# A conditioned hyperbolic attention layer on one core: fp16 casts to ScalarE for the first batch, the conditioning bias as one-row matmuls, x loaded first

## The chip, the cores and the metric

One core of one Trainium2 chip runs the whole layer in one launch. The metric is device time in microseconds (us). The kernel before took 407.9 us, the median of three runs (406.4 to 408.12). One further execution was profiled: 406.31 us, of which its trace spans 404.1 us.

## The reference

x is (2, 1024, 256): two sequences ("batches") of 1024 tokens. A conditioning vector per batch gives six rows of 256 numbers. logmap0 and expmap0 scale a row by a function of its norm.

```python
ada = t_emb @ w_ada + b_ada                      # (2, 1, 1536)
sh_msa, sc_msa, g_msa, sh_mlp, sc_mlp, g_mlp = split(ada, 6)
xm = expmap0(layer_norm(logmap0(x)) * (1 + sc_msa) + sh_msa)
q, k, v = (to_heads(plin(xm, w, b)) for w, b in (w_q, w_k, w_v))   # 16 heads of 16
attn = softmax(logmap0(q) @ logmap0(k).T / 4)
attn_out = plin(from_heads(expmap0(attn @ logmap0(v))), w_o, b_o)
x1 = mobius_add(x, expmap0(g_msa * logmap0(attn_out)))
xm = expmap0(layer_norm(logmap0(x1)) * (1 + sc_mlp) + sh_mlp)
ff = plin(plin(xm, w_f1, b_f1), w_f2, b_f2)
out = x + mobius_add(x1, expmap0(g_mlp * logmap0(ff)))
```

plin(x, w, b) is expmap0(logmap0(x) @ w + b).

## The kernel before, in words

**Tiles.** The 2048 tokens are 16 tiles of 128 rows, 8 a batch. Up to the scores they go in eight chunks n of two tiles; chunks 0 to 3 are the first batch. For each chunk, VectorE (DVE) makes the modulated rows u; TensorE (PE) turns them (`uT.n`) and multiplies by the projection weights: `za.n` (queries and keys of the first tile), `zv.n` (values of both), `zb.n` (queries and keys of the second). DVE evicts each with a row factor and the bias. `split.n`: ScalarE (ACT) squares the rows, DVE adds them up by head and derives the head factors in some ten small steps.

**parts.** `parts.n` (around L1248) scales queries and keys by these factors (one multiply) and writes each number as a high fp16 part and a low one: DVE casts both tiles (L1254), subtracts (two instructions), and makes three copies (L1258 to L1261), so that one fp16 product carries four part products. GpSimd (POOL) meanwhile multiplies the values of the same chunk (`parts.n` in its list). SP then issues four transposing DMAs to `kT` and `qT`.

**Attention.** 256 units (8 groups of four heads and 512 queries, 8 key tiles each, two units a key tile). Unit n is a pair of score matmuls into one of three score buffers in PSUM and an exponential on ACT (`exp`, L702, 128x1024). After two units, `sums` (L889, written `|` in the lists) multiplies the exponentials by the values. The first 16 units need key tiles 0 to 3, units 16 to 23 tiles 4 and 5, units 24 to 31 tiles 6 and 7. The exponentials of every fourth key tile go to the buffer `w_sb`, so that its rows in the trace mark units 6 and 7, 14 and 15, 22 and 23 and so on.

**Conditioning.** `ada.0` to `ada.5` are (128x512) products, of which 0 to 2 are batch 0. Only `ada.0` gets its bias as a matmul with one row (L790); to the others POOL adds a copy of the bias that a DMA has spread over 128 partitions (`mods_ready`). `foldT`, `foldF`, `foldP`, `foldB` multiply the two feed-forward weight matrices and biases together once.

**The rest of the layer.** For each of four query blocks (512 rows): `heads` (turn and divide the sums), `y` (output projection), `gy`, `mid_sq`, `x1`, `u2T`, `ffG`, `ffF`, `end_y`, `end_sq`, `end_tanh`, store. The row statistics go through small steps on POOL for blocks 0 to 2 (`mid`, `end`, `end_norm`). The last block (`last_unit`) comes when the exponentials are over.

**Order.** Each engine executes one list in order: `PE_AT` and `ACT_AT` say which jobs stand at HEAD and which after a given unit, `DVE_ORDER`, `POOL_ORDER` and `SP_ORDER` are plain lists. An engine waits at a job until what the job needs is there, and everything behind it in its list waits too. `x_norm.1` and `x_rstd.1` are the row statistics of the second batch. `take` and `drained` are waits for a PSUM bank to be filled and evicted.

```python
piece = [(0, 2), (2, 4), (4, 6), (6, 8), (8, 12), (12, 16)]   # x by tiles; 0, 2, 4, 5 on SP, 1 and 3 on ACT
load_x(0); dma(cond); load_x(2); dma(w_ada) x3; dma(w_qkv); dma(w_f1); dma(w_f2); load_x(4); load_x(5)   # SP
```

Of the kernel before, what the change touches and what calls it, by code (L numbers as in the profile page):

```python
# [1503 lines left out]
```

## Time and profile before

| | |
|---|---|
| runs | 406.4, 407.9, 408.12 us |
| profiled execution | 406.31 us |
| its span in the trace | 404.1 us, 6381 instructions |
| PE busy | 336.8 us (83%) |
| DVE busy | 315.1 us (78%) |
| ACT busy | 288.6 us (71%) |
| POOL busy | 82.6 us (20%) |
| chain that ended last | PE 37%, DVE 33%, ACT 16%, issue 8%, DMA 3% |

The profile's 40 slices of 10.1 us each, the busy share in tenths:

```
PE   0799999699999999999988998999998899803750
DVE  3889999983694987998797939777748857779696
ACT  1163346699999978988999899979999969140231
POOL 2032208222101004103405040232140242200001
PEclk 9999999899999999999999999999999999955975
```

Times count from the start of the span. The stretch up to about 92 us is the first batch's preparation, with the first 24 units inside it; then come the units up to 345 us; then the last query block.

### The profile page before, as it was taken

The page shows a single profiled execution, that of the slowest core. Times are in us where ns is not written, and L with a number is a line of the kernel's source. Part 1 is how long each engine was busy: PE and PEld are TensorE (multiplying, and loading weights), DVE is VectorE, ACT ScalarE, POOL GpSimd, SP SyncE. Part 2 cuts the span into 40 slices and gives each one's busy share as a digit, 9 for nine tenths or more (in the row PEclk, how much of TensorE's full clock was granted, in tenths as well). Part 3 has the DMA queues.
Part 4 walks back from the last instruction along what each step waited for, and adds up shares of the span by engine and source line. Part 5 has one row for each costly group of instructions (what it writes and reads, how often), then busy time and mean ns, then how long its engine had stood idle before and what let it go on. Part 6 is the DMA issues. An engine that isn't in the chain of part 4 may idle for free.

```text
span 404.1 us, 6381 instructions
## 1 busy us (share of the span) xinstructions
PE 336.8 (83%) x2094; PEld 127.8 (32%) x2094; DVE 315.1 (78%) x1074; ACT 288.6 (71%) x408; POOL 82.6 (20%) x208
## 2 busy tenths in 40 slices
PE   0799999699999999999998988999998899803750
PEld 0256755022323143133512311441411261401440
DVE  3889999983694987998797939777748857779696
ACT  1163346699999978988999899979999969140231
POOL 2032208222101004103405040232140242200001
PEclk9999999899999999999999999999999999955975
DMA  7950550551041140240000600000100000000001
GB/s 280 392 199 2 104 104 3 104 83 22 2 79 27 25 82 1 28 79 0 2 2 0 157 1 2 0 2 0 54 3 0 1 2 2 30 22 1 0 0 53
DMA packets 37920, 19.67 MB, mean 49 GB/s; under 512 B 34560, under 2 KB 34816, under 8 KB 37632
## 3 DMA queue, kind: packets, MB, share of 16 engines
q1 hardware_dynamic: 36736, 16.78, 17.0%
q10 hardware_dynamic: 1152, 2.49, 1.7%
q8 instruction: 16, 0.26, 0.3%
q14 instruction: 16, 0.13, 0.1%
HBM read 8.79 MB, written 2.10 MB: 27 GB/s over the span
## 4 chain that ended last, share of the span: by engine, by line
PE 37%; DVE 33%; ACT 16%; issue 8%; DMA 3%; SPq 1%; DVEq 0%; ACTq 0%
PE acc_ps L889 12%; ACT probs L702 10%; PE sc_ps L873 7%; PE sc_ps L765 6%; PE acc_ps L765 6%; DVE small L1435 5%; DVE small L1427 3%; ACT w_sb L702 3%; DVE proj L1435 3%; DVE parts L1427 3%; DVE small L1232 2%; DVE proj L1427 2%; DVE parts L1254 2%; PE sc_ps L780 2%; DMA x_sb<-in_x 2%
## 5 line engine op out<-in xcount | busy, mean ns | idle before, releaser
L702 ACT ACTIVATE probs<-sc_ps 128x1024 f32<-128x1024 f32 x192 | 183.6, 1042 | 12.9 <-PE sc_ps L873 11.8
L873 PE MATMUL sc_ps<-qT,kT 64*128 64x512 f16 x512 | 84.2, 384 | 16.3 <-ACT probs L702 11.2
L889 PE MATMUL acc_ps<-probs,v 128*17 128x512 f32 x768 | 97.2, 598 | 0.1
L702 ACT ACTIVATE w_sb<-sc_ps 128x1024 f32<-128x1024 f32 x64 | 63.6, 1043 | 8.8 <-PE sc_ps L873 8.8
L873 PEld LDWEIGHTS sc_ps<-qT,kT 64*128 64x128 f16 x512 | 20.0, 93 | 126.9 <-ACT probs L702 84.4
L1427 POOL TENSOR_TENSOR small<-small 128x4 f32<-128x4 f32 (+2 forms) x113 | 44.7, 405 | 51.6 <-DVE small L1427 31.9
L1431 POOL TENSOR_SCALAR small<-small 128x4 f32<-128x4 f32 (+3 forms) x40 | 10.4, 260 | 168.0 <-ACT proj L650 72.5
L889 PE MATMUL acc_ps<-w_sb,v 128*17 128x512 f32 x256 | 34.5, 612 | 0.0
L1435 DVE SCALAR_TENSOR_TENSOR small<-small 128x4 f32<-128x4 f32 (+3 forms) x156 | 29.8, 194 | 4.9
L889 PEld LDWEIGHTS acc_ps<-probs,v 128*17 128x17 f32 x768 | 15.6, 96 | 37.6 <-issue 28.7
L765 PE MATMUL acc_ps<-wqkv_sb,proj 128*128 128x512 f32 (+1 forms) x64 | 24.6, 522 | 1.1 <-DVE proj L1205 0.9
L780 PE MATMUL sc_ps<-qT,kT 128*128 128x512 f16 x34 | 9.8, 456 | 18.2 <-DVE lay L1435 18.2
L1427 DVE TENSOR_TENSOR small<-small 128x4 f32<-128x4 f32 (+2 forms) x128 | 21.0, 175 | 3.4
L765 PE MATMUL sc_ps<-wqkv_sb,proj 128*128 128x256 f32 (+1 forms) x64 | 21.5, 470 | 0.0
L1279 DVE STREAM_TRANSPOSE attn<-acc_ps 128x512 f32<-128x512 f32 x16 | 11.4, 712 | 11.7 <-PE acc_ps L889 11.7
L1435 DVE SCALAR_TENSOR_TENSOR proj<-acc_ps,small,bqkv_sb 128x512 f32<-128x512 f32 (+1 forms) x16 | 9.9, 642 | 11.8 <-POOL small L1432 7.7
L1427 POOL TENSOR_TENSOR v<-proj,small 128x256 f32<-128x256 f32 x8 | 9.7, 1228 | 37.3 <-DVE small L1435 37.3
L693 ACT ACTIVATE lay<-proj 128x768 f32<-128x768 f32 x8 | 6.5, 838 | 14.1 <-DVE proj L1435 14.1
L765 PEld LDWEIGHTS acc_ps<-wqkv_sb,proj 128*128 128x128 f32 x64 | 11.5, 190 | 11.9 <-issue 10.0
L933 DVE CUSTOM_DVE_ANT_0 mods<-qT 128x256 f32<-128x256 f32 x36 | 14.3, 422 | 0.8 <-DVE small L933 0.2
L765 PEld LDWEIGHTS sc_ps<-wqkv_sb,proj 128*128 128x128 f32 x64 | 11.6, 189 | 7.1 <-issue 4.2
L650 ACT ACTIVATE qT<-lay 128x256 f32<-128x256 f32 x16 | 6.5, 423 | 10.1 <-DVE lay L1435 10.1
(162 smaller groups left out, 485.3 us busy)
## 6 DMA issues: line engine op xcount, KB each, us to landing
qT<-in_w_ada SPq DMA_DIRECT2D x3, 512.0 KB, 10.9
out_x<-lay SPq DMA_DIRECT2D x3, 512.0 KB, 2.6
attn<-in_w_f SPq DMA_DIRECT2D x1, 1024.0 KB, 15.5
w_sb<-in_w_f SPq DMA_DIRECT2D x1, 1024.0 KB, 17.6
x_sb<-in_x SPq DMA_DIRECT2D x2, 512.0 KB, 19.3
...
```

Source lines behind the costliest of these rows:

```text
L702: act.activation(probs_at[kt % RING][:, 2 * (n % 2):2 * (n % 2) + 2], sc_ps[:, SLOT[n]], ACT.Exp, scale=1.0 / math.sqrt(HD)).then_inc(prob ...
L765: mm = pe.matmul(o, lhs(k), rhs(k), start=(k == 0), stop=(k == KD - 1))
L780: pe.matmul(bank, kT[:, B - 1, 0, 0:P], qT[:, B - 1, 0, 0:QW], start=True, stop=True)
L873: mm = pe.matmul(sc_ps[:, SLOT[n], j], kT[rows, b, 2 * hg + n % 2, P * kt:P * (kt + 1)], qT[rows, b, 2 * hg + n % 2, QW * qh:QW * (qh + 1) ...
L889: mm = pe.matmul(acc_ps[32 * j:32 * j + HD + 1, g % 2], v1[:, TB * b + kt, HG * hg + j], probs_at[n % RING][:, j], start=(kt == 0), stop=( ...
L933: return dve.tensor_tensor_reduce(junk, a, a, 1.0, 0.0, ALU.mult, ALU.add, total)
L1232: link(dve.tensor_reduce(ss[:, 3 * H * t:3 * H * (t + 1)], sqs[n][:, t].rearrange("p (h e) -> p h e", e=HD), AX_X, ALU.add))
L1254: his.append(mark(dve.tensor_copy(hi_parts[:, t], z_rows[:, t])))
L1279: dve.transpose(by_query, acc_ps[:, n % 2]).then_inc(bank_free[n % 2], 1)
L1427: return self.eng.tensor_tensor(o, a, b, op)
L1431: return self.eng.tensor_scalar(o, a, s1, None, op1)
L1435: return self.eng.scalar_tensor_tensor(o, a, s, b, op1, op2)
```

## The change

The four edits, and the lists that were written anew around them:

- **Casts.** For chunks 0 to 3, ACT makes the two casts to the high fp16 part and one of the three copies (`k_parts[:, :, 3]`). DVE multiplies, waits for each cast, subtracts, and makes the other two copies. SP's key transposes wait for ACT's copy as well.
- **Bias.** All six `ada` products get the bias as a one-row matmul; b_ada is loaded as one row on one partition (6 KB) instead of 128 copies (768 KB). POOL's five additions go; who waited for them waits for ACT's eviction.
- **Start.** The vector `cond` is loaded behind x on ACT's queue and not between the x pieces on SP's; PE multiplies the identity 40 times (fp16, 128x256) before `ada.0`.
- **End.** The last sums of the last block are all DVE's, two tiles and two tiles; POOL did two of the four.
- **Lists.** `ada.3` stands before `uT.0` and `ada.2` no longer between `uT.0` and `za.0`; `ada.5` moves from the head to unit 12; on ACT `foldP.0` moves from unit 1 to the head, before `split.2`; on DVE `x_norm.1` moves before `split.3`; `kT.7` goes before `qT.6`. In later units jobs stand some units elsewhere, for instance `y.2` at 141 (137), `y.4` at 203 (198), `u2T.4` to `ffF.5` all at 241 (236, 238, 240).

```diff
-BUSY_BEFORE_Y, BUSY_BEFORE_U2T = 10, 24
+BUSY_BEFORE_Y, BUSY_BEFORE_U2T, BUSY_BEFORE_ADA = 10, 24, 40
+CASTS_ON_ACT = 4
@@ PE_AT
-    HEAD: "ada.0 ada.1 uT.0 ada.2 za.0 zv.0 zb.0 uT.1 foldT.0 ada.3 foldT.1 ada.4 foldT.2 foldT.3 za.1 zv.1"
-        " zb.1 foldF.0 uT.2 ada.5 za.2 zv.2 zb.2 uT.3 foldP.0",
-    1: "foldF.1", 4: "za.3", 5: "zv.3", 7: "zb.3", 9: "| |", 11: "|", 12: "|", 13: "|", 16: "| |", 19: "| |",
+    HEAD: "ada.0 ada.1 ada.2 ada.3 uT.0 za.0 zv.0 zb.0 ada.4 foldT.0 foldT.1 uT.1 foldT.2 foldT.3 za.1 zv.1"
+        " zb.1 uT.2 foldF.0 za.2 zv.2 zb.2 uT.3 foldP.0",
+    1: "foldF.1", 4: "za.3 zv.3", 6: "zb.3", 7: "|", 10: "|", 11: "|", 12: "ada.5", 14: "| |", 18: "|",
...
@@ ACT_AT
-    HEAD: "ada.0 ada.1 u_first.0 uT.0 ada.2 u_rest.0 split.0 uT.1 foldT.0 foldT.1 ada.3 ada.4 foldT.2 foldT.3"
-        " split.1 foldF.0 uT.2 ada.5 uT.3 split.2",
-    1: "foldP.0 foldF.1", 7: "split.3", 22: "foldB.0", 32: "u_sq.4", 35: "split.4", 51: "u_sq.5", 56: "split.5",
+    HEAD: "ada.0 ada.1 ada.2 u_first.0 uT.0 u_rest.0 ada.3 split.0 ada.4 foldT.0 foldT.1 foldT.2 foldT.3 uT.1"
+        " parts.0 split.1 uT.2 parts.1 foldF.0 uT.3 foldP.0 split.2",
+    1: "foldF.1", 4: "parts.2", 11: "split.3", 12: "ada.5", 18: "parts.3", 21: "foldB.0", 34: "u_sq.4",
...
@@ DVE_ORDER
-    " x_stats.1 zb.2 split.2 parts.2 za.3 zv.3 zb.3 split.3 parts.3 x_norm.1 u.4 uT.4 heads.0 za.4 zv.4"
+    " x_stats.1 zb.2 split.2 parts.2 za.3 zv.3 zb.3 x_norm.1 split.3 parts.3 u.4 uT.4 heads.0 heads.1 za.4"
...
-        bada_sb = k_later[:, TB * D:TB * D + 6 * D]
+        bada_sb = k_later[0:1, TB * D:TB * D + 6 * D]
@@ block.sync
             load_x(0)
-            sp.dma_start(cond_sb, cond_t).then_inc(ld_cond, 16)
             load_x(2)
...
                     sp.wait_ge(parts_ready, n // CH + 1)
+                    if kind == "kT" and n < CH * CASTS_ON_ACT:
+                        sp.wait_ge(k_hi_ready, n // CH + 1)
@@ block.gpsimd
-                elif kind == "last_unit":
-                    for t in range(2):
-                        pool.wait_ge(gx_ready, t + 1)
-                        pool.wait_ge(ax_ready, UT + t + 1)
-                        work.add(u2[:, t], u2[:, t], y_sb[:, t]).then_inc(out_added, 1)
-                elif kind == "ada" and n > 0:
-                    drained(pool, kind, n)
-                    pair = mods[:, n // 3, 2 * (n % 3):2 * (n % 3) + 2].rearrange("p m d -> p (m d)")
-                    work.add(pair, pair, bada_sb[:, 512 * (n % 3):512 * (n % 3 + 1)]).then_inc(mods_ready, 1)
@@ block.scalar
-            act.dma_start(bada_sb, b_ada.partition_broadcast(P)).then_inc(ld_bada, 16)
+            act.dma_start(cond_sb, cond_t).then_inc(ld_cond, 16)
+            act.dma_start(bada_sb, b_ada.rearrange("(o n) -> o n", o=1)).then_inc(ld_bada, 16)
...
+                elif kind == "parts" and n < CASTS_ON_ACT:
+                    act.wait_ge(scaled_ready, n + 1)
+                    if n:
+                        turned(act, n - 1)
+                    for t in range(CH):
+                        act.activation(hi_parts[:, t], z_rows[:, t], ACT.Copy).then_inc(hi_ready, 1)
+                    act.wait_ge(hi_ready, CH * (n + 1))
+                    act.activation(k_parts[:, :, 3], k_parts[:, :, 0], ACT.Copy).then_inc(k_hi_ready, 1)
@@ block.tensor
+                    bank, filled = take(kind, n)
                     if n == 0:
+                        pe.wait_ge(consts, 1)
+                        for _ in range(BUSY_BEFORE_ADA):
+                            pe.matmul(bank[:, 0:D], identf[:].bitcast(F16)[:, 0:P], identf[:].bitcast(F16), start=True,
+                                      stop=True)
                         pe.wait_ge(ld_cond, 16)
                         pe.wait_ge(bias_ready, 3)
...
-                    if n == 0:
-                        pe.matmul(bank, one[0:1].to_broadcast([1, P]), bada_sb[0:1, part], start=True, stop=False)
+                    pe.matmul(bank, one[0:1].to_broadcast([1, P]), bada_sb[0:1, part], start=True, stop=False)
@@ last_unit, DVE
-                for t in range(2, UT):
-                    dve.wait_ge(gx_ready, t + 1)
-                    dve.wait_ge(ax_ready, UT + t + 1)
-                    ins = tt(u2[:, t], u2[:, t], y_sb[:, t], ALU.add)
...
+                for half in range(2):
+                    tiles = (2 * half, 2 * half + 1)
+                    for t in tiles:
+                        stt(u2[:, t], gz[:, t], b_[:, t:t + 1], x_sb[:, UT * n + t], ALU.mult, ALU.add
+                            ).then_inc(gx_ready, 1)
+                    for t in tiles:
+                        dve.wait_ge(gx_ready, t + 1)
+                        dve.wait_ge(ax_ready, UT + t + 1)
+                        tt(u2[:, t], u2[:, t], y_sb[:, t], ALU.add).then_inc(out_added, 1)
@@ parts, DVE
+                    if n < CASTS_ON_ACT:
+                        scaled.then_inc(scaled_ready, 1)
+                        for t in range(CH):
+                            dve.wait_ge(hi_ready, CH * n + t + 1)
+                            mark(tt(lo_parts[:, t], z_rows[:, t], hi_parts[:, t], ALU.subtract))
+                        after(work.count)
```

## Rows read from the trace of the kernel before

**Rows 1.** Busy us (instructions) by stretch: length, PE, PEld, DVE, ACT, POOL; clock, DMA, GB/s.
```profile
100.00:150.00 50.00, 48.09 (x317) 15.55 (x315) 37.24 (x90) 44.83 (x56) 2.39 (x6) 1.00 0.22 43
```

**Rows 2.** Timeline 0 to 24 us: start, length, engine, line, tiles, [idle before <-releaser].
```profile
8.44 1.41 DVE L998 BATCH_NORM_STATS2 small<-x_sb 128x6 f32<-128x256 f32 x4 [2.03 <-DMA x_sb<-in_x]
8.79 1.69 POOL L602 TENSOR_SCALAR kT<-kT 128x256 f32<-128x256 f32 x2 [7.28 <-DMA kT<-in_b_ada]
...
10.62 2.04 PE L790 MATMUL sc_ps<-kT,small 1*128 1x512 f32 x2 [10.62 <-POOL kT L602]
...
19.22 0.88 DVE L1435 SCALAR_TENSOR_TENSOR kT<-x_sb,small,mods 128x256 f32<-128x256 f32 x2 [0.54 <-DVE small L1427]
...
20.94 0.66 PE L773 MATMUL acc_ps<-identf,kT 128*128 128x128 f32 x4 [2.76 <-DVE kT L1435]
...
21.43 1.88 PE L794 MATMUL sc_ps<-qT,small 128*128 128x512 f32 x4
...
21.64 0.60 ACT L656 ACTIVATE proj<-acc_ps 128x512 f32<-128x512 f32 x1 [0.20 <-PE acc_ps L773]
```

**Rows 3.** Timeline 34 to 39 us, `parts.0`.
```profile
34.68 1.22 DVE L1427 TENSOR_TENSOR proj<-proj,small 128x1024 f32<-128x1024 f32 x1
34.73 2.41 POOL L1427 TENSOR_TENSOR v<-proj,small 128x256 f32<-128x256 f32 x2 [6.26 <-DVE small L1435]
...
35.94 1.49 DVE L1254 CAST parts<-proj 128x512 f16<-128x512 f32 x2
...
37.35 1.28 DVE L1427 TENSOR_TENSOR parts<-proj,parts 128x512 f16<-128x512 f32 x2
```

**Rows 4.** Chain that ended last (start, length, what): casts of chunk 4, and `u2T.4`, `u2T.5`.
```profile
113.11 0.76 DVE parts L1254 x2
...
320.65 1.02 PE sc_ps L773 x8
```

**Rows 5.** Timeline 56 to 76 us, first units, `parts.2`, `split.3`.
```profile
56.83 0.61 PE L873 MATMUL sc_ps<-qT,kT 64*128 64x512 f16 x4 [0.97 <-DMA qT<-parts]
...
57.27 0.84 ACT L693 ACTIVATE lay<-proj 128x768 f32<-128x768 f32 x1 [1.90 <-DVE proj L1435]
...
62.58 1.23 DVE L1427 TENSOR_TENSOR proj<-proj,small 128x1024 f32<-128x1024 f32 x1
...
62.91 0.38 ACT L676 ACTIVATE fg<-acc_ps 128x256 f32<-128x256 f32 x1 [1.46 <-PE acc_ps L817]
...
63.35 3.79 ACT L702 ACTIVATE probs<-sc_ps 128x1024 f32<-128x1024 f32 x4
...
65.01 7.49 POOL L1427 TENSOR_TENSOR mods<-mods,kT 128x512 f32<-128x512 f32 x5
65.25 3.43 DVE L1427 TENSOR_TENSOR parts<-proj,parts 128x512 f16<-128x512 f32 x2
...
71.29 1.36 DVE L1261 COPY parts<-parts 128x512 f16<-128x512 f16 x1
...
74.12 1.58 ACT L693 ACTIVATE lay<-proj 128x768 f32<-128x768 f32 x2 [4.00 <-DVE proj L1435]
```

**Rows 6.** Timeline 85 to 92 us: first and last step of `x_norm.1`; unit 23.
```profile
85.03 0.36 DVE L1427 TENSOR_TENSOR small<-small 128x8 f32<-128x8 f32 x2
...
90.49 0.17 DVE L1427 TENSOR_TENSOR small<-small 128x8 f32<-128x8 f32 x1
...
91.47 1.06 ACT L702 ACTIVATE w_sb<-sc_ps 128x1024 f32<-128x1024 f32 x1
```

**Rows 7.** Timeline 342 to 400 us: end of the units, and the last sums.
```profile
342.74 0.48 POOL L1427 TENSOR_TENSOR small<-small 128x4 f32<-128x4 f32 x2
...
344.89 0.21 ACT L747 ACTIVATE small<-small 128x4 f32<-128x4 f32 x1
...
346.04 2.33 PE L780 MATMUL sc_ps<-qT,kT 128*128 128x512 f16 x10
...
398.37 2.61 DVE L1435 SCALAR_TENSOR_TENSOR lay<-lay,small,x_sb 128x256 f32<-128x256 f32 x4
```

More of the change, by code:

```diff
@@ L226 @@
 IN_SPARE = frozenset(words(
-    "ada.0 ada.1 ada.3 ada.4 ada.5 ffF.1 ffF.2 ffF.4 ffG.2 ffG.4 foldB.0 foldF.1 foldT.2 uT.0 uT.1 uT.4"
-    " uT.5 uT.6 uT.7 y.0 y.4 za.0 za.2 za.3 za.4 za.5 za.6 za.7 zb.0 zb.5 zb.6 zv.0 zv.1"))
+    "ada.0 ada.2 ada.3 ada.5 ffF.0 ffF.1 ffF.2 ffG.4 ffG.7 foldF.1 u2T.4 u2T.7 uT.0 uT.3 uT.4 uT.5 uT.6"
+    " uT.7 y.0 y.2 y.4 za.1 za.3 za.4 za.5 za.6 za.7 zb.1 zb.2 zb.4 zb.6 zv.1"))
 def bank_plan():
@@ L401, in build @@
         consts = sem("consts")
-        bias_ready, mods_ready = sem("bias_ready"), sem("mods_ready")
+        bias_ready = sem("bias_ready")
         bank_full = [sem(f"bank{i}_full") for i in range(8)]
@@ L430, in build @@
         heads_ready = sem("heads_ready")
+        scaled_ready, hi_ready, k_hi_ready = sem("scaled_ready"), sem("hi_ready"), sem("k_hi_ready")
         dots_ready = sem("dots_ready")
@@ L572, in _ @@
             for kind, n in JOBS["sp"]:
-                if kind in ("kT", "qT"):
+                if kind == "kT" or kind == "qT" and n >= QUERIES_ON_ACT:
                     sp.wait_ge(parts_ready, n // CH + 1)
+                    if kind == "kT" and n < CH * CASTS_ON_ACT:
+                        sp.wait_ge(k_hi_ready, n // CH + 1)
                     b, cols_ = n // TB, slice(P * (n % TB), P * (n % TB + 1))
@@ L693, in _ @@
                         act.activation(sqs[n][:, t], z[:, t], ACT.Square).then_inc(zsq_ready, 1)
+                elif kind == "parts" and n < CASTS_ON_ACT:
[6 more added lines that the diff above has]
+                    act.activation(k_parts[:, :, 3], k_parts[:, :, 0], ACT.Copy).then_inc(k_hi_ready, 1)
+                elif kind == "qT" and n < QUERIES_ON_ACT:
+                    act.wait_ge(parts_ready, n // CH + 1)
+                    act.dma_start_transpose(qT[:, n // TB, :, P * (n % TB):P * (n % TB + 1)], q_rows[:, n % CH]
+                                            ).then_inc(qT_ready[n], 16)
                 elif kind == "exp":
@@ L794, in _ @@
                         mm = pe.matmul(bank, cond_sb[:, k, n // 3:n // 3 + 1].to_broadcast([P, P]), ada_sb[:, k, part],
-                                       start=(k == 0 and n > 0), stop=(k == KD - 1))
+                                       start=False, stop=(k == KD - 1))
                     mm.then_inc(filled, 1)
@@ L1166, in last_unit @@
                 mobius_ab(2 * n + 2)
-                for t in range(UT):
-                    stt(u2[:, t], gz[:, t], b_[:, t:t + 1], x_sb[:, UT * n + t], ALU.mult, ALU.add
-                        ).then_inc(gx_ready, 1)
-                for t in range(2, UT):
-                    dve.wait_ge(gx_ready, t + 1)
-                    dve.wait_ge(ax_ready, UT + t + 1)
-                    ins = tt(u2[:, t], u2[:, t], y_sb[:, t], ALU.add)
-                    if t < UT - 1:
-                        mark(ins)
-                ins.then_inc(out_ready, 1)
+                for half in range(2):
[7 more added lines that the diff above has]
+                        tt(u2[:, t], u2[:, t], y_sb[:, t], ALU.add).then_inc(out_added, 1)
             x_stats(0)
@@ L1192, in _ @@
                     if tiles.start in (0, TB):
-                        if b:
-                            dve.wait_ge(mods_ready, 3 * b)
-                        else:
-                            drained(dve, "ada", 0)
+                        drained(dve, "ada", 3 * b)
                     if tiles.start in (0, TB):
@@ L1250, in _ @@
                     pair = z[:, :, 0:2 * D].rearrange("p t (h e) -> p t h e", e=HD)
-                    link(tt(pair, pair, f[:, :, 0:2 * H].unsqueeze(3).to_broadcast([P, CH, 2 * H, HD]), ALU.mult))
-                    his = []
-                    for t in range(CH):
-                        his.append(mark(dve.tensor_copy(hi_parts[:, t], z_rows[:, t])))
-                    for t in range(CH):
-                        after(his[t])
-                        mark(tt(lo_parts[:, t], z_rows[:, t], hi_parts[:, t], ALU.subtract))
-                    mark(dve.tensor_copy(k_parts[:, :, 3], k_parts[:, :, 0]))
-                    after(work.count - 1)
+                    scaled = tt(pair, pair, f[:, :, 0:2 * H].unsqueeze(3).to_broadcast([P, CH, 2 * H, HD]), ALU.mult)
+                    if n < CASTS_ON_ACT:
[4 more added lines that the diff above has]
+                        after(work.count)
+                    else:
+                        link(scaled)
+                        his = []
+                        for t in range(CH):
+                            his.append(mark(dve.tensor_copy(hi_parts[:, t], z_rows[:, t])))
+                        for t in range(CH):
+                            after(his[t])
+                            mark(tt(lo_parts[:, t], z_rows[:, t], hi_parts[:, t], ALU.subtract))
+                        mark(dve.tensor_copy(k_parts[:, :, 3], k_parts[:, :, 0]))
+                        after(work.count - 1)
                     mark(dve.tensor_copy(q_parts[:, :, 2:4], q_parts[:, :, 0:2]))
@@ L1308, in _ @@
                     if UT * n % TB == 0:
-                        dve.wait_ge(mods_ready, 3 * b + 1)
+                        drained(dve, "ada", 3 * b + 1)
                     tt(x1, y_sb, mods[:, b, G1].unsqueeze(1).to_broadcast([P, UT, D]), ALU.mult).then_inc(gy_ready, 1)
@@ L1341, in _ @@
                     if UT * n % TB == 0:
-                        dve.wait_ge(mods_ready, 3 * (UT * n // TB) + 2)
+                        drained(dve, "ada", 3 * (UT * n // TB) + 2)
                     for t in range(UT):
```

8 lines of the change are left out of this document (4 added, 4 removed), and 52 rows, old and new, of tables (ACT_AT, DVE_ORDER, PE_AT, POOL_ORDER).

## The prediction, made before the changed kernel ran

> **What bounds the kernel now.** I read the page's 40 slices first, then the table of busy time by stretches, the chain of waits for the first 100 us, and the timelines of four engines where the change works. After 100 us the units run with PE busy for 48.1 of 50 us and ACT for 44.8, while DVE has 12.8 us to spare [rows 1]: PE and ACT hold each other up there. From unit 23, which ends at 92.5, to the last exponential at 344.9 [rows 6, 7] a unit takes (344.9 - 92.5) / 232 = 1.09 us. Nothing in the change lightens this stretch, so the question is how early unit 23 comes, and whether the lead survives.
>
> Before that, the chain belongs to DVE in the first batch's preparation. Three things are to be seen. The start waits 2.03 us for x, and PE's first product waits for POOL's work on the bias, which waited 7.28 us for its DMA [rows 2]. In `parts.0` the casts take 1.49 us beside POOL's multiplication, in chunk 4 without POOL 0.76 [rows 3, 4]. In `parts.2` POOL adds the conditioning bias for 7.49 us, the two subtractions take 3.43 us instead of 1.28, a copy takes 1.36, and DVE is done at 72.65 instead of some 5.4 us earlier; ACT meanwhile stands 4.00 us before `split.3`, with the exponentials queued behind it [rows 3, 5].
>
> **The change, part by part.**
>
> *x first.* The spread bias (768 KB) leaves ACT's queue and `cond` no longer precedes a piece of x. The gain lies between 0 and the whole idle 2.03; I take 1.9, since the transfer that goes is three times as large as the piece waited for. The first u rows then start at 17.3 instead of 19.22 and the first two tiles are done at 19.0 [rows 2].
>
> *Conditioning.* Each `ada` is now a one-row product and two others, six PE instructions. At the start of the work a 512-column instruction took 1.02 us after PE had stood idle, in `ada.2` 0.47: the lower (1.2 GHz) and the upper level of its clock [rows 2]. The 40 identity products are to bring the upper one. Such a row is absent; ten fp16 products of 512 columns took 2.33 us, so 256 columns cost 0.12, and double at the lower level: 40 take 4.7 to 9.3, from 1.5 us on, and hide in the wait. The bias row needs POOL's 1.69 us [rows 2] after a shorter transfer; `ada.0` can start between 8 and 10.6 (today's time), I take 9.0. Four `ada` in front of `uT.0` cost 4 x 6 x 0.43 to 0.47 = 10.4 to 11.3, so `uT.0` starts at 19.4 (19.0 to 21.9) against 20.94: -1.5. Behind it, `za.0` waited for `ada.2` (1.88); now it waits for the eviction, 0.66 + 0.60 + 0.1 from `uT.0`'s start [rows 2], which is some 0.9 earlier. Sum at the first projection: **-2.4** (-3.1 to +0.1). The five new one-row products are 5 x 0.94 = 4.7 us of PE; three stand in the wait for x, `ada.4` and `ada.5` use a stretch where `foldF` filled PE.
>
> *Casts.* No row shows an ACT cast of this shape. ACT's 128x512 copy took 0.60 and 128x768 0.84 [rows 2, 5]; I take 0.6. DVE's 1.49 (0.76 without POOL) becomes a wait of 0.65 for the first cast, with the second beside the subtraction, and the third copy is hidden behind DVE's subtractions. The gain is 0.9 a chunk if the subtraction runs free, below nothing (-0.1) if it queues behind POOL's whole multiplication, as the 3.43 us row allows. I take 0.5, in the middle, for chunks 0 and 1: **-3.4** at the end of `parts.1`. The first score pair comes at 53.4 instead of 56.83 [rows 5], PE's own list ending there at about the same time.
>
> The Trainium skill (SBUF — State Buffer, Who interferes with whom) says that a DVE instruction with two SBUF inputs and a GpSimd instruction that reads SBUF exclude each other for a whole instruction. This speaks against the change: POOL's two value products would start when the multiplication ends and hold up the first subtraction. By it the gain is 0.4 instead of 0.9; the term of 0.5 stands without it.
>
> *ACT's list.* `foldP.0` with its square (0.60 and, as an exponential of the same shape, 1.06 [rows 2, 6]) moves in front of `split.2`: +1.7. The second square of `split.2`, at 57.27, comes at 57.3 - 3.4 + 1.7 = 55.6, and DVE's multiplication for `parts.2`, at 62.58 [rows 5], 5.3 us behind that: 60.9 to 62.1. ACT comes to it later: `foldF.1` was evicted 6.1 us after the first score pair [rows 5], so at 59.5 and 0.65 long, and units 2 to 4 (four took 3.79 [rows 5], so 0.94 each) end at 62.9. Two casts (to 64.0), subtraction, two copies: DVE is through `parts.2` at **65.3** instead of 72.65 [rows 5], -7.3. The 5.4 us of POOL's additions are the largest term. They are gone whatever else happens; late next is ACT's own list.
>
> *Second half of it.* Chunk 3: three evictions 2.3, then `x_norm.1`, 5.6 us [rows 6], now in front of `split.3`: 73.2; 5.4 to the multiplication and 1.2 for it: 79.8. ACT: from 64.6, units 5 to 18 are 14 x 0.94 = 13.2, `split.3` 1.6 [rows 5], `ada.5` 0.6: 80.0. The two meet. Casts and copy to 81.9, five units and `foldB` to **87.2** for unit 23, against 92.5 [rows 6]: -5.3. The keys of tile 7 land about then: DVE is done at 82.4, and `kT.7` is now second on SP's queue, not fourth. On SP nothing new is queued behind the wait for ACT's copy: it ends before DVE's last two copies.
>
> *Later.* ACT's and PE's work is the same from here, DVE has `x_norm.1` behind it; I let the lead stand. The order of later units is priced below. *End.* DVE does four sums instead of two (0.75 more), but its four rows before them took 2.61 us beside POOL's two [rows 7], where two rows alone take 0.88 [rows 2]: -0.1 (-0.9 to +0.8).
>
> Sum: -5.3 - 0.1 = -5.4, so 406.3 - 5.4 = 400.9 for an execution like the profiled one. The median of the runs is 1.6 higher: 407.9 - 5.4 = **402.5**.
>
> **Rivals.**
>
> *The clock is not kept.* If the 40 products end too early, or too much of them runs at the lower level, the first `ada` run at 1.02 us an instruction, as today [rows 2]: seven of them cost 0.5 more each, 3.5. The gain at the first projection is eaten and unit 23 moves by about 2.5: 405. For it: PE is idle between 6 and 9 in one bound. Against: by the middle of the bounds the 40 products end about when the bias is ready, with no rest worth the name.
>
> *Slower: the last full block comes too late.* In PE's list `u2T.4` stands at unit 241, not 236. Today it runs at 320.65 [rows 4], and the norm that the last tanh needs is ready at 343.2, 22.6 us later, 1.7 before the last exponential lets ACT go [rows 7]. With only 14 units left, 14 x 1.09 = 15.3 us, the norm would be 7.3 us behind the last exponential: tanh at 344.9 - 5.3 + 7.3 = 346.9 and the time 407.9 + 2.0 = 410. It decides once the chain from `u2T.4` to the norm stays above 15.3 + 7.0 = 22 us. Against: the six feed-forward jobs now stand together without units and sums between them, which shortens that chain by some 5 us and puts those units behind it.
>
> *The lead is given back in the middle.* `y.2` at 141 and `y.4` at 203, four and five units later, cost 4 to 5 us if DVE's chain through a block, not the units, sets the pace: 407, no change. For: the new lists put each block's DVE work later relative to the units, as if it were late. Against: DVE has 12.8 of 50 us free [rows 1].
>
> *Everything adds up.* Head -3.1, casts 0.9 in all four chunks, no meeting at unit 18: the keys of tile 7 come up to 12 us earlier, of which the exponentials can use about 10: 398.
>
> **How the numbers follow.** Forecast 0.62 (402.5, own range 399 to 405.5), clock 0.12 (405), last block too late 0.08 (410), given back 0.08 (407), everything 0.10 (398). A change within 0.5% (2.0 us, 405.9 to 409.9) can't be told from none. Faster: 0.61 + 0.08 + 0.10 = 0.79; slower: 0.07; the rest, 0.14, the same. The range leaves out the worst of the last-block cases and the best: 397.5 to 407.
>
> **What would show it.** The first u rows near 17.3; `uT.0` near 19.4 with the `ada` instructions at 0.43 to 0.47; first score pair near 53.4; `parts.2` done near 65, its subtractions near 1.3 us; unit 23 ending near 87; the last exponential near 339.5. ACT idle before its cast of chunk 2 or 3 for more than 2 us would say that DVE, not ACT, is late. I am wrong if unit 23 comes within 2 us of today's, or if the distance from it to the last exponential grows by more than 3 us.

## The result, and the profile after

| | runs | median | range | ratio to before, 95% interval |
|---|---|---|---|---|
| before | 4 | 407.86 us | 406.4 to 408.12 | |
| after | 4 | 402.70 us | 401.89 to 403.57 | 0.9881 [0.9848, 0.9915] |
| after, second comparison | 5 (before: 24, 406.79) | 403.04 us | 402.7 to 403.91 | 0.9911 [0.9892, 0.993] |

The change is faster by 3.75 to 5.2 us by the medians; the forecast was 402.5. Medians and ratios, here and in the table of the experiments, leave out executions that were slow throughout (three of twelve in no_warm and three of twelve in loads_before). The profiled execution of after took 403.57 us, span 401.3: the slowest of its four, while the one of before (406.31) was near its fastest. From profile to profile only 2.8 us are gained, and the sum of the prediction, 5.4, is judged against that first.

Page of after: busy time, and the shares of the chain that ended last.

```profile
PE 344.1 (86%) x2144; PEld 132.7 (33%) x2144; DVE 304.2 (76%) x1064; ACT 295.3 (74%) x420; POOL 76.4 (19%) x201
...
PE 49%; ACT 22%; DVE 17%; issue 9%; DMA 1%; POOL 0%; SPq 0%; DVEq 0%; ACTq 0%; POOLq 0%
```

In the kernel before, PE's share of the chain was 37% and DVE's 33%: the chain has gone over from DVE to PE. Timeline of after, 0 to 24 us (the rows that answer to [rows 2]):

```profile
1.52 7.43 PE L794 MATMUL sc_ps<-identf 128*128 128x256 f16 x40 [1.52 <-POOL identf L598]
...
5.20 2.71 DVE L1007 BATCH_NORM_STATS2 small<-x_sb 128x6 f32<-128x256 f32 x8 [5.20 <-DMA x_sb<-in_x]
...
6.26 1.68 POOL L604 TENSOR_SCALAR kT<-kT 1x256 f32<-1x256 f32 x2 [4.74 <-DMA kT<-in_b_ada]
...
8.88 1.12 PE L799 MATMUL sc_ps<-kT,small 1*128 1x512 f32 x2
...
9.93 1.98 PE L803 MATMUL sc_ps<-qT,small 128*128 128x512 f32 x4
...
17.25 0.88 DVE L1448 SCALAR_TENSOR_TENSOR kT<-x_sb,small,mods 128x256 f32<-128x256 f32 x2 [0.54 <-DVE small L1440]
...
20.64 0.60 PE L779 MATMUL acc_ps<-identf,kT 128*128 128x128 f32 x4
...
22.02 2.17 PE L771 MATMUL acc_ps<-wqkv_sb,proj 128*128 128x512 f32 x5 [0.78 <-ACT proj L650]
```

The idle of 2.03 in DVE's statistics [rows 2] is gone and the u rows start at 17.25, against 19.22. PE has no pause from 1.52 to 21.2. The four `ada` run at the upper level (granted clock 1.00, 0.48 us for each of the four products, against 0.90 in no_warm below) and still fill 8.88 to 20.64: 2.94 each.

Timeline of after, `parts.0` [rows 3], then 54 to 73 us [rows 5], then unit 23 [rows 6]:

```profile
33.62 1.23 DVE L1440 TENSOR_TENSOR proj<-proj,small 128x1024 f32<-128x1024 f32 x1
33.67 2.24 POOL L1440 TENSOR_TENSOR v<-proj,small 128x256 f32<-128x256 f32 x2 [7.28 <-DVE small L1448]
...
34.88 1.15 ACT L693 ACTIVATE parts<-proj 128x512 f16<-128x512 f32 x2 [1.06 <-DVE proj L1440]
...
35.54 1.51 DVE L1440 TENSOR_TENSOR parts<-proj,parts 128x512 f16<-128x512 f32 x2 [0.70 <-ACT parts L693]
...
37.43 0.29 DVE L1274 COPY parts<-parts 128x512 f16<-128x512 f16 x1
...
54.60 0.61 PE L882 MATMUL sc_ps<-qT,kT 64*128 64x512 f16 x4 [0.36 <-DMA qT<-parts]
...
62.13 1.22 DVE L1440 TENSOR_TENSOR proj<-proj,small 128x1024 f32<-128x1024 f32 x1
...
63.84 1.18 ACT L693 ACTIVATE parts<-proj 128x512 f16<-128x512 f32 x2
64.53 1.29 DVE L1440 TENSOR_TENSOR parts<-proj,parts 128x512 f16<-128x512 f32 x2 [1.18 <-ACT parts L693]
...
66.20 0.29 DVE L1274 COPY parts<-parts 128x512 f16<-128x512 f16 x1
...
72.82 1.59 ACT L687 ACTIVATE lay<-proj 128x768 f32<-128x768 f32 x2
...
86.71 1.95 ACT L708 ACTIVATE w_sb<-sc_ps 128x1024 f32<-128x1024 f32 x2
```

`parts.0` takes 4.10 us from its multiplication to its last copy (before 4.69). `parts.2` is done at 66.49 instead of 72.65, its subtractions back at 1.29, and ACT no longer stands idle ahead of `split.3`. Unit 23 ends at 88.66, against 92.53.

Busy us by stretch (columns as in [rows 1]), first units of after:

```profile
54.60:88.60 34.00, 33.17 (x198) 13.37 (x198) 24.81 (x78) 31.57 (x42) 7.62 (x11) 1.00 0.31 59
```

PE 33.2 and ACT 31.6 of 34 us: here the units' own engines are the limit now and DVE has 9 us to spare. In `parts.2` DVE waits 1.18 for ACT's cast, in `parts.3` 1.59, and ACT stands idle before neither: ACT, not DVE, is late there.

The lead over before, unit by unit (the end of the exponential, worked out from start and length): 3.9 at unit 23, 2.4 at 71, 6.0 at 143, 5.0 at 183, 4.7 at 231, 7.4 at 239, 3.0 at 247 and at 255. It holds until the last feed-forward block that is put together among the units. Timelines of after: PE's first transposes of that block and the first score product behind it; ACT and POOL's last norm step, 322 to 342 us:

```profile
319.52 0.66 PE L779 MATMUL acc_ps<-identf,lay 128*128 128x128 f32 x4
...
327.32 0.39 PE L882 MATMUL sc_ps<-qT,kT 64*128 64x512 f16 x2
...
322.53 1.01 ACT L708 ACTIVATE probs<-sc_ps 128x1024 f32<-128x1024 f32 x1
327.75 1.02 ACT L708 ACTIVATE probs<-sc_ps 128x1024 f32<-128x1024 f32 x1 [4.20 <-PE sc_ps L882]
329.26 1.02 ACT L708 ACTIVATE probs<-sc_ps 128x1024 f32<-128x1024 f32 x1 [0.49 <-PE sc_ps L882]
330.77 1.94 ACT L708 ACTIVATE probs<-sc_ps 128x1024 f32<-128x1024 f32 x2 [0.49 <-PE sc_ps L882]
...
340.39 0.23 POOL L1444 TENSOR_SCALAR small<-small 128x4 f32<-128x4 f32 x1
...
341.81 0.24 ACT L753 ACTIVATE small<-small 128x4 f32<-128x4 f32 x1
```

The kernel before, ACT at the same block:

```profile
326.51 1.03 ACT L702 ACTIVATE w_sb<-sc_ps 128x1024 f32<-128x1024 f32 x1 [1.14 <-PE sc_ps L873]
...
330.69 1.03 ACT L702 ACTIVATE probs<-sc_ps 128x1024 f32<-128x1024 f32 x1 [2.25 <-PE sc_ps L873]
```

In after PE does the six jobs of the block in a row, from 319.52 to 327.32, and ACT waits for the score product behind them: 4.20, then 0.49 twice, 5.18 us in all. In the kernel before units stood between the same jobs and ACT was idle for 1.14, 2.25 and 0.26, together 3.65.

Timeline of after, PE, the last block's keep-busy products and its first transposes:

```profile
367.49 7.90 PE L786 MATMUL sc_ps<-qT,kT 128*128 128x512 f16 x24 [18.22 <-DVE lay L1448]
375.22 0.60 PE L779 MATMUL sc_ps<-identf,lay 128*128 128x128 f32 x4
```

From unit 255 to the end of the span it takes 59.3 us, against 59.1.

### The profile page after: what moved, and what is told of

It is laid out like the page before. It is cut to its first block, busy times and chain, and to the rows that moved or that the text cites. A ratio compares the mean times of both kernels' runs of the same rounds, so it can differ in the third digit from the quotient of the medians.

```text
span 401.3 us, 6488 instructions
## 1 busy us (share of the span) xinstructions
PE 344.1 (86%) x2144; PEld 132.7 (33%) x2144; DVE 304.2 (76%) x1064; ACT 295.3 (74%) x420; POOL 76.4 (19%) x201
## 4 chain that ended last, share of the span: by engine, by line
PE 49%; ACT 22%; DVE 17%; issue 9%; DMA 1%; POOL 0%; SPq 0%; DVEq 0%; ACTq 0%; POOLq 0%
ACT probs L708 14%; PE acc_ps L898 12%; PE acc_ps L771 8%; PE sc_ps L882 8%; PE sc_ps L771 7%; ACT w_sb L708 5%; PE sc_ps L803 2%; DVE small L1448 2%; DVE small L1440 2%; PE sc_ps L786 2%; PE sc_ps L794 2%; DVE lay L1448 1%; PE acc_ps L826 1%; PE sc_ps L799 1%; DVE qT L1448 1%
## 5 line engine op out<-in xcount | busy, mean ns | idle before, releaser
L898 PE MATMUL acc_ps<-w_sb,v 128*17 128x512 f32 x256 | 33.5, 595 | 0.2 <-ACT w_sb L708 0.2
L1024 DVE RECIPROCAL small<-small 128x4 f32<-128x4 f32 x8 | 1.4, 174 | 18.6 <-POOL small L1444 18.5
L1440 DVE TENSOR_TENSOR parts<-proj,parts 128x512 f16<-128x512 f32 x16 | 10.8, 712 | 4.2 <-ACT parts L693 4.2
```

What stands on the lines that cost most here:

```text
L898: mm = pe.matmul(acc_ps[32 * j:32 * j + HD + 1, g % 2], v1[:, TB * b + kt, HG * hg + j], probs_at[n % RING][:, j], start=(kt == 0), stop=( ...
L1440: return self.eng.tensor_tensor(o, a, b, op)
```

## The experiments

Twelve runs followed, in four sittings, each beside runs of the kernel before. The table gives the start of `uT.0` and of the first score product and the ends of units 23 and 255. All times in it but the medians are of one trace each. Where only the start of `ada.0` differs, two traces of the same kernel agree within 0.3 us up to unit 255, and within 0.6 from there to the end.

| kernel | `uT.0` | first scores | unit 23 | unit 255 | from there to the end | median | ratio to before |
|---|---|---|---|---|---|---|---|
| before | 20.94 | 56.83 | 92.53 | 345.00 | 59.1 | | |
| after, again | 20.46 | 54.45 | 88.50 | 341.82 | 58.8 | 403.04 | 0.9911 [0.9892, 0.993] |
| casts_off | 20.28 | 55.41 | 89.46 | 342.5 | 59.8 | 403.39 | 0.9925 [0.9898, 0.9952] |
| bias_only (on before) | 20.95 | 64.06 | 94.53 | 348.05 | 58.9 | 407.63 | 1.0023 [1.0004, 1.0043] |
| ada3_later | 18.82 | 57.45 | 91.50 | 344.8 | 59.4 | 406.14 | 0.9972 [0.9949, 0.9995] |
| no_warm | 23.33 | 58.17 | 92.22 | 345.5 | 59.3 | 407.03 | 1.0016 [0.9992, 1.0041] |
| ada4_late | 20.50 | 54.46 | 88.51 | 344.64 | 59.6 | 406.00 | 1.0003 [0.998, 1.0026] |
| ff_spread | 20.49 | 54.45 | 88.50 | 343.86 | 60.4 | 406.25 | 1.0003 [0.9975, 1.003] |
| u2t_14 | 20.19 | 54.18 | 88.23 | 341.53 | 56.6 | 401.08 | 0.9869 [0.9849, 0.9889] |
| loads_before | 23.96 | 57.95 | 92.00 | 345.30 | 58.2 | 405.83 | 0.9994 [0.9961, 1.0026] |
| pool_bias | 20.91 | 55.00 | 94.27 | 347.57 | 58.3 | 407.56 | 1.0019 [1.0002, 1.0035] |
| best1 | 20.75 | 54.73 | 88.78 | 342.99 | 56.6 | 401.63 | 0.9866 [0.9845, 0.9886] |
| best2 | 20.44 | 54.36 | 88.41 | 341.28 | 57.3 | 400.41 | 0.9847 [0.9825, 0.9868] |

**a_again**, the new kernel unchanged.

> The changed kernel as it is, as a base for the others on the same chip: 402.7 us (401.9 to 403.6), ratio to the kernel before 0.985 to 0.991. In its profile unit 23 should again end near 88.6 us (92.5 before) and the lead of some 4.7 us at unit 231 should again shrink to about 3 at unit 255. If that loss is chance, it is not there in this profile.

The unit ends fall within 0.2 us of the first trace of after, the losses of lead too: they belong to the kernel, not to one execution.

**casts_off**, the casts back on DVE.

```diff
-CASTS_ON_ACT = 4
+CASTS_ON_ACT = 0
```

> The casts of the first batch go back to DVE, everything else as changed. Theory (each chunk's DVE chain is 0.6 us shorter by the casts on ACT): parts.0 ends 0.6 later, parts.1 1.2 later, the first score pair about 1.2 later, unit 23 about 1 later, 403.7 us. Rival (ACT's list bounds the first units, and six ACT instructions of 0.6 us stood in it): unit 23 comes at the same time or up to 2 us earlier, 401 to 402.7 us.

Timelines of casts_off, DVE and PE:

```profile
34.52 1.49 DVE L1267 CAST parts<-proj 128x512 f16<-128x512 f32 x2
35.93 1.28 DVE L1440 TENSOR_TENSOR parts<-proj,parts 128x512 f16<-128x512 f32 x2
...
55.41 0.61 PE L882 MATMUL sc_ps<-qT,kT 64*128 64x512 f16 x4 [0.93 <-DMA qT<-parts]
```

First scores and unit 23 come 0.96 us later than in the second trace of after, unit 255 0.7 later. Counted from `uT.0`, which came 0.18 earlier, the first two numbers are 1.14. The medians (0.35 apart) can't tell this from nothing; the traces can. The casts carry between a quarter and 0.3 of the gain at unit 23.

**bias_only**, the kernel before with the one-row products alone: every `ada` gets its bias as a matmul, POOL's five additions and `mods_ready` go, the other lists and the loads stay. (The last line of the diff stands for the five additions.)

```diff
-                    if n == 0:
-                        pe.matmul(bank, one[0:1]..., bada_sb[0:1, part], start=True, stop=False)
+                    pe.matmul(bank, one[0:1]..., bada_sb[0:1, part], start=True, stop=False)
-                    work.add(pair, pair, bada_sb[...]).then_inc(mods_ready, 1)      # POOL
```

> The kernel before with one edit: all six conditioning products get their bias as a one-row matmul, POOL's five additions go; order, loads and casts as before, and no warming products. Theory (POOL's additions hold up DVE in chunk 2 by 5.4 us): the two subtractions of parts.2 take 1.3 us and not 3.4, parts.2 ends some 4 us earlier (the one-row products put about 2 us in front of the first projection), ACT's 4 us wait before split.3 is nearly gone, 405 to 406 us. Rival (the start sets the gain and the stall in chunk 2 would have been hidden): about 2 us slower than before, 409 to 410 us.

Timelines of bias_only, PE at `ada.2` and DVE in `parts.2`:

```profile
21.54 1.40 PE L785 MATMUL sc_ps<-kT,small 1*128 1x512 f32 x2
22.87 3.78 PE L789 MATMUL sc_ps<-qT,small 128*128 128x512 f32 x4
...
72.99 1.28 DVE L1419 TENSOR_TENSOR parts<-proj,parts 128x512 f16<-128x512 f32 x2
```

The stall in `parts.2` is gone, 1.28 instead of 3.43 [rows 5], and the kernel is no faster. `ada.2`, still between `uT.0` and `za.0`, now takes 4.9 us (granted clock 0.58 from 21.5 to 26.4), and the first projection waits until 26.44 instead of 23.15. Its own products run slowly too, and the one-row products of `ada.3` to `ada.5` stand ahead of the next two chunks: the first scores come 7.2 us late. From there to unit 23 it takes 30.5 us instead of 35.7, so the stall gives 5.2 back and 2.0 remain. Theory and rival each had half.

**pool_bias against loads_before.** loads_before is the new kernel with the loads of before; pool_bias adds to it POOL's additions behind `parts.2` in place of the one-row products.

```diff
 load_x(0)
+sp.dma_start(cond_sb, cond_t).then_inc(ld_cond, 16)
 load_x(2)
-act.dma_start(cond_sb, cond_t).then_inc(ld_cond, 16)
-act.dma_start(bada_sb, b_ada.rearrange("(o n) -> o n", o=1)).then_inc(ld_bada, 16)
+act.dma_start(bada_sb, b_ada.partition_broadcast(P)).then_inc(ld_bada, 16)
# pool_bias, besides
-POOL_ORDER: parts.2 x_rstd.1 parts.3 u_sq.4
+POOL_ORDER: parts.2 ada.1 ada.2 ada.3 ada.4 x_rstd.1 parts.3 ada.5 u_sq.4
```

> Edit: the new kernel with the loads as in the kernel before: cond between the two pieces of x on SP's queue, the conditioning bias spread over 128 partitions (768 KB) on ACT's. All products and lists stay new. Theory (the loads gave two things, x 1.9 us earlier and the bias 1.8 us earlier): DVE's first statistics wait 2 us again and the u rows start near 19.2, ada.0 starts near 10.6, uT.0 near 22.4 (20.5 now), the units end 1.8 to 2.5 us later, comparison 405 to 405.5. Rival (the transfers share bandwidth, not order, so that what is loaded first changes little): u rows within 0.5 us of 17.3 and the comparison within 0.5 us of 403.0.

> Edit: loads_before, and in addition POOL adds the bias for ada.1 to ada.5 again behind its values of chunk 2, in place of the one-row products, all other lists new. To be read against loads_before. Theory (POOL's additions stall DVE in parts.2, 5.4 us, the largest term of the prediction): the conditioning is 3 us shorter, uT.0 near 20 to 21, first scores 1 to 3 us earlier than in loads_before, but parts.2's subtractions take 3.4 us again, parts.2 is done 4 to 6 us later, unit 15 ends 4 to 6 us later and unit 23 2.5 to 5 us later than in loads_before; comparison 407 to 409. Rival (with the new lists ScalarE, not DVE, is late in these units, or the 3 us of one-row products weigh as much as the stall): the stall is there, but unit 23 is within 1.5 us of loads_before, and so is the comparison.

Timeline of loads_before, the start:

```profile
1.52 6.31 PE L794 MATMUL sc_ps<-identf 128*128 128x256 f16 x40 [1.52 <-POOL identf L599]
10.58 1.09 PE L799 MATMUL sc_ps<-kT,small 1*128 1x512 f32 x2 [2.75 <-POOL kT L605]
11.61 3.42 PE L803 MATMUL sc_ps<-qT,small 128*128 128x512 f32 x4
...
8.32 1.41 DVE L1007 BATCH_NORM_STATS2 small<-x_sb 128x6 f32<-128x256 f32 x4 [1.92 <-DMA x_sb<-in_x]
```

Both gains of the loads are there as the theory had them: x waits 1.92 us again, `ada.0` starts at 10.58. A third was not expected: PE now stands 2.75 us between the warm-up and `ada.0`, and `ada.0`'s four products take 3.42 instead of 1.98 (granted clock 0.77 from 9 to 14.5). `uT.0` comes 3.5 us later than in the second trace of after, and so do the units. The rival, by which the order of the loads changes little, falls. The lost clock does not belong to the late load alone: pool_bias, with the same loads, kept the upper level in its trace. Timeline of pool_bias, DVE in `parts.2`:

```profile
64.92 3.28 DVE L1448 TENSOR_TENSOR parts<-proj,parts 128x512 f16<-128x512 f32 x2 [1.23 <-ACT parts L697]
...
69.54 1.35 DVE L1282 COPY parts<-parts 128x512 f16<-128x512 f16 x1
```

In pool_bias unit 7 ends 2.95 us earlier than in loads_before (69.29 against 72.24); unit 15, behind the stall, ends 2.27 later (84.53 against 82.26), and unit 23 and unit 255 keep the 2.27. From unit 7 to unit 15 the stall costs 2.95 + 2.27 = 5.2 us. bias_only gave the same 5.2 by another way. The 2.95 are not the one-row products alone: by after's rows three pairs of them ahead of `uT.0` are 3 x 1.05 = 3.15, and besides pool_bias keeps the upper clock (a warm-up of 7.47 us and a gap of 1.74), but waits 1.08 for w_ada. The theory holds in kind, but its sizes were too large: unit 15 was to come 4 to 6 later and unit 23 2.5 to 5. The stall is the largest single term, as predicted, but by this estimate some three fifths of it pay for the products that replace it.

**no_warm**, without the 40 products.

```diff
-BUSY_BEFORE_Y, BUSY_BEFORE_U2T, BUSY_BEFORE_ADA = 10, 24, 40
+BUSY_BEFORE_Y, BUSY_BEFORE_U2T, BUSY_BEFORE_ADA = 10, 24, 0
```

> Edit: the new kernel without the 40 products ahead of ada.0. Theory (the products buy TensorE's upper clock for the conditioning, and the conditioning sets the start of the first projection): ada.0 starts at about 8 us, when its bias lies ready, but its products take 1.02 us each in place of some 0.5 as ada.0's did in the kernel before, so uT.0 starts at 22.5 to 24 in place of 20.64, unit 23 ends 2 to 3 us later (about 91) and the comparison reads 405 to 406. Rival (the first products of ada.0 to ada.3 raise the clock themselves within one or two of them, so that the warm-up only delays ada.0 by 0.9): uT.0 starts at 20 to 21 and the comparison is within 0.5 us of the new kernel's 403.0.

Timeline of no_warm, PE at the start:

```profile
9.04 2.04 PE L799 MATMUL sc_ps<-kT,small 1*128 1x512 f32 x2 [9.04 <-POOL kT L604]
11.01 3.59 PE L803 MATMUL sc_ps<-qT,small 128*128 128x512 f32 x4
```

Theory, and more: `ada.0` alone takes 5.5 us instead of 2.9, `uT.0` comes 2.87 later, and the first scores 3.7 (besides, chunk 1's multiplication waits 1.03 for a transposing DMA of chunk 0). The comparison loses the whole gain of the change. The row of the granted clock reads 1.00 here (9 to 14.5 us) although the products take twice as long; only their length points to the lower level, 1.2 GHz.

**ada3_later** and **ada4_late**, one `ada` each moved on PE (and on ACT).

```diff
# ada3_later
-HEAD: "ada.0 ada.1 ada.2 ada.3 uT.0 za.0 zv.0 zb.0 ada.4 foldT.0 ...
+HEAD: "ada.0 ada.1 ada.2 uT.0 za.0 zv.0 zb.0 ada.3 ada.4 foldT.0 ...
# ada4_late
-HEAD: "... zb.0 ada.4 foldT.0 ...", 26: "|", 29: "| |"
+HEAD: "... zb.0 foldT.0 ...", 26: "|", 28: "ada.4", 29: "| |"
```

> The changed kernel with ada.3 moved from before uT.0 to behind zb.0 (PE and ACT). Theory A (uT.0, ready at 18.95 and run at 20.64 behind ada.3, is on the chain): uT.0 near 19, first projection 1.6 earlier, unit 23 1.3 earlier, 401.3 us. Theory B (PE has work without a pause up to the first score pair, so what is moved within the head changes nothing): the 1.6 us are lost again by za.1, the first score pair stays at 54.6, 402.7 us.

> Edit: ada.4, which only serves batch 1, goes from between zb.0 and foldT.0 to unit 28; nothing else moves. It is the reverse of the run that put ada.3 there. Theory (TensorE's list between zb.0 and za.1 is on the chain to the first scores): za.1 2.9 us earlier (about 31), the first score pair 52 to 53 in place of 54.6, unit 23 ends 1.5 to 2.5 us earlier (86 to 87), and of that 1 to 2 us is left at the end, since ada.4's 3 us come back at unit 28 where TensorE is 95% busy: 401 to 402.5. Rival (DVE's splits and parts set the first score pair, as the run with ada.3 moved showed for the first chunk, where scaled.0 kept its place): the first score pair moves by under 0.5 us and the comparison is within 0.5 us of 403.0, or later by ada.4's 3 us at unit 28.

Timelines, ada3_later (PE) and then ada4_late (PE, ACT):

```profile
18.82 0.66 PE L779 MATMUL acc_ps<-identf,kT 128*128 128x128 f32 x4 [1.13 <-DVE kT L1448]
...
36.78 3.50 PE L771 MATMUL acc_ps<-wqkv_sb,proj 128*128 128x512 f32 x11 [1.17 <-ACT proj L650]
```

```profile
39.08 0.66 PE L779 MATMUL acc_ps<-identf,kT 128*128 128x128 f32 x4 [1.78 <-DVE proj L1448]
...
96.97 1.94 ACT L708 ACTIVATE w_sb<-sc_ps 128x1024 f32<-128x1024 f32 x2 [0.98 <-PE sc_ps L882]
```

With `ada.3` behind `zb.0`, `uT.0` comes 1.6 to 1.8 us earlier, but `za.1` starts at 36.78 instead of 33.88 and everything after it is one `ada` late: theory A of that run falls, and theory B, by which nothing was to change, falls as well. Its reverse should then have gained, and did not: with `ada.4` gone from the same place PE only stands 1.78 us for DVE, and first scores and unit 23 are the same to 0.01 us. PE's list and DVE's chunks are level there: in these two runs one `ada` more on PE cost its length, and one less gained nothing. At unit 28 the moved `ada.4` costs 2.8 us, nearly its whole length: there PE is the limit. The rival of ada4_late is right.

**ff_spread**, **best1** and **best2**, the last full feed-forward block; **u2t_14**, the tail.

```diff
# ff_spread
-    241: "u2T.4 u2T.5 ffG.4 ffG.5 ffF.4 ffF.5", 242: "|", 243: "|", 245: "|",
+    241: "u2T.4 u2T.5", 242: "|", 243: "ffG.4 ffG.5 |", 245: "ffF.4 ffF.5 |",
# u2t_14: BUSY_BEFORE_U2T 24 -> 14.  best1: 24 -> 12, x_stats.1 behind zb.2, and
+    241: "u2T.4 u2T.5 ffG.4 ffG.5", 242: "ffF.4 |", 243: "ffF.5 |", 245: "|",
# best2: 24 -> 14, and in the plan of the score buffers
-                until[i], used[i] = exps + HOLD, count
+                until[i], used[i] = exps + (0 if exps > 240 else HOLD), count
```

> Edit: the last feed-forward block put together before the end is spread again over units 241, 243 and 245 (transposes, first and second products) in place of all at unit 241. Theory (the pile-up at unit 241 costs the 1.6 us of lead that the new kernel loses there, ScalarE's one idle of 4.2 us): idle of ScalarE around unit 241 about 2.5 us in all, unit 255 ends 1 to 1.6 us earlier (340.4 to 341), time 401.5 to 402. Rival (the block is late anyway, so that its norm is what ends last): the units end earlier but the last block's norm waits for end_norm, the tail grows by as much, and the comparison stays within 0.5 us of 403.0.

> Edit: 14 in place of 24 keep-busy products ahead of each of the late u2T steps. Theory (in the tail the keep-busy products end after u2's rows are there, 375.2 against about 372): u2T.6 starts 2.5 to 3 us earlier and the tail after unit 255 is 57 to 58 us in place of 59.3, time 400.5 to 402. Rival (the products that follow lose the upper clock, since the shorter run ends before u2's rows are there): the tail is the same or up to 2 us longer, 403 to 405.

> Edit: three small ones on the new kernel, each to be read at its own place. (1) 12 keep-busy products ahead of the late u2T steps in place of 24 (14 gave 2.2 us): the tail after unit 255 is 56.2 to 56.7 us in place of 58.8. (2) x_stats.1 behind zb.2 on DVE in place of ahead of it, where DVE stood 1.7 us for ScalarE's squares: parts.2 done 0.8 to 2.4 us earlier if DVE is what is late; unit 23 0 to 1 us earlier. Rival: PE's and ScalarE's own work fills the first units (31.6 of 34 us busy), unit 23 the same. (3) in the last feed-forward block put together before the end, ffF.4 and ffF.5 each go behind a unit of their own (242, 243): ScalarE's idle of 4.2 us there falls to 2.5 to 3.5, unit 255 0.8 to 1.3 us earlier. Rival: the norm of that block becomes late by as much. All three: 399 to 401; none but (1): 401.

> Edit: the run with 14 keep-busy products, and besides, behind unit 240 the plan gives a score buffer back at once in place of three units later, so that units 242 to 244 use three different score buffers and not one and the same. The order of all jobs stays. Theory (what the new kernel loses in the last feed-forward block, against the kernel before, is that its three jobs hold two or three of the three score buffers at a time, and units 242 to 244 go one after another through the one left: ScalarE idles 0.49, 0.49 behind its 4.20): the idle of 4.20 stays within 0.3, the two of 0.49 go, unit 247 and unit 255 end 0.8 to 1.2 us earlier (about 340.6 for a start like that of the 14-product run), the last norm still in time, 400.0 to 400.5 in the comparison. Rival (the 7 us of TensorE's products stand in a row, so TensorE, not the buffers, is late after them): units 247 and 255 within 0.3 us of the 14-product run and 401.1 in the comparison.

Timelines, ff_spread (ACT), u2t_14 (PE), best2 (ACT):

```profile
327.98 1.94 ACT L708 ACTIVATE probs<-sc_ps 128x1024 f32<-128x1024 f32 x2 [2.78 <-PE sc_ps L882]
334.19 1.02 ACT L708 ACTIVATE w_sb<-sc_ps 128x1024 f32<-128x1024 f32 x1 [4.27 <-PE sc_ps L882]
...
345.76 0.20 ACT L753 ACTIVATE small<-small 128x4 f32<-128x4 f32 x1 [1.91 <-POOL small L1440]
```

```profile
367.05 4.96 PE L786 MATMUL sc_ps<-qT,kT 128*128 128x512 f16 x14 [18.21 <-DVE lay L1448]
371.85 0.60 PE L779 MATMUL sc_ps<-identf,lay 128*128 128x128 f32 x4
```

```profile
328.79 1.02 ACT L708 ACTIVATE probs<-sc_ps 128x1024 f32<-128x1024 f32 x1 [0.28 <-PE sc_ps L882]
330.09 1.94 ACT L708 ACTIVATE probs<-sc_ps 128x1024 f32<-128x1024 f32 x2 [0.28 <-PE sc_ps L882]
```

Spreading the block, wholly or by halves (best1), does not save the 4.2 us idle; it makes more of it (2.78 and 4.27; in best1 0.72, 3.46 and 2.20), unit 255 comes 2.0 and 0.9 us later (best1's later start of 0.28 taken off), and in ff_spread the norm is 1.91 late as well: ACT's tanh waits for it. That is the mechanism of the prediction's slower rival, at 1.91 us.

Turning over the score buffers sooner (best2) shortens the two small idles from 0.49 to 0.28 and brings 0.4 us at unit 247, while the 4.20 stays: the buffers have a share, a smaller one than expected.

In the tail 14 products end when the first u2 rows are ready: counted from unit 255, PE goes on 2.9 us earlier than in after, and 2.2 to 2.8 us of it reach the end (58.8 and 59.3 to 56.6). With 12, `u2T.6` waits 0.22 for the rows and nothing more is gained. The rival's lost clock comes or stays away whatever the number: the last sixteen products take 3.69 in after, u2t_14 and best1, and 5.38 in a_again and best2 (granted clock 1.00 in after, 0.68 in a_again). It costs nothing: from their start to the end of the span it is 19.8 to 19.9 us in all five, with DVE busy beside them. best2's 14 ran at 0.42 each instead of 0.35, so that its tail is 0.7 longer.

Moving `x_stats.1` left unit 23 where it was, as its rival had it. best2 has the lowest median, 400.41 us, and is ahead of the kernels before and after; from u2t_14 the ratios do not tell it apart. The orders of the later jobs, written anew with the four edits, were not run by themselves.

## Why the prediction was right, and where it was not

**x first:** right. 1.97 us earlier, 1.9 predicted; loads_before takes it back.

**Conditioning:** the mechanism right, the size off: -1.1 at the first projection (22.02 against 23.15) instead of -2.4. The failed term is "Four `ada` in front of `uT.0` cost 4 x 6 x 0.43 to 0.47 = 10.4 to 11.3". They took 11.76, on average 0.49 for each of the six instructions: the one-row products take 1.05 for two and the others 1.91 for four. `ada.0` itself started at 8.88, 9.0 predicted, at the upper level. `uT.0` therefore came at 20.64, not 19.4; the u rows had been ready since 18.92. With that 1.2 us the first scores came at 54.60 instead of 53.4, and nothing later made up for it. That it carries through is seen in after, a_again, u2t_14 and best1: `uT.0` starts between 20.19 and 20.75, and in all four unit 23 ends 68.0 us later. In the prediction's own sum, the better bound of -3.1 does not follow from its terms: `uT.0` at 19.0 gives -2.8.

**Casts:** right, 0.59 a chunk in the trace against 0.5, and 0.96 to 1.14 for two chunks by casts_off. That 0.5 was the middle of its bounds is in part luck: the lower one, -0.1, follows from no row shown (in [rows 3] POOL's multiplication ends at 37.14, which would leave some 0.3). The subtractions took 1.51 beside POOL and 1.29 without: POOL costs 0.22, where its multiplication still had 0.37 to run. The exclusion that the Trainium skill names (SBUF — State Buffer, Who interferes with whom), from which the prediction worked out a gain of 0.4, shows here as a cost, but a smaller one.

**ACT's list and POOL's additions:** right. The stall that was put at 5.4 us measured 5.2, in bias_only and in pool_bias. The multiplication for `parts.2` started at 62.13 (60.9 to 62.1 predicted), `parts.2` was done at 66.49 (65.3), and the multiplication of chunk 3 ended at 80.62 (79.8). Unit 23 moved by 3.9, not 5.3; 1.2 of the difference is the conditioning's.

**Later, "I let the lead stand":** wrong by 0.8. Between units 23 and 231 the lead even grew by 0.8, and in the last feed-forward block it lost 1.6. This was the place of the slower rival, though not by its price: the norm stayed in time by 1.2 us, while the block itself cost the units 1.6 us more than in the kernel before, nearly all of it in ACT's idle time (5.18 against 3.65). The escape was narrow: from `u2T.4` to the norm it took 21.1 us (319.52 to 340.62), against the 22 from which the rival was to decide. The jobs put together shortened that chain by 1.8, not by "some 5 us" (in the kernel before it ran from 320.65 to 343.56; the prediction read 343.2). PE's jobs in a row make the 4.20, but why spreading them does not give it back is not shown; 0.4 of the loss is the buffers.

**End:** -0.1 predicted, +0.2 measured. The sums did save what they should; the keep-busy products took 7.90 instead of 7.52 in this trace and sat on the path.

The three misses are 1.4, 0.8 and 0.3, together 2.6 us: the whole difference between 5.4 predicted and 2.8 from profile to profile. That the median still fell at 402.7, beside the forecast of 402.5, is in part luck. The forecast was taken off a median of three executions, 407.9; in the four later sittings the kernel before had medians of 406.25 to 406.79, and the second comparison gives 3.75 instead of 5.2. The gain is right in sign and mechanism, and the sum 0.2 to 1.7 us too large by the medians.

**Rivals.** The lost clock is real: in no_warm it costs the whole gain, not the 2.5 us that were priced, and in loads_before it is nearly half of the 3.5 us. "Everything adds up" and "given back in the middle" did not come.
